# TensorE's order within a tick of a hand-woven schedule: front work ahead of the attention core

## The chip, the core and the metric

The kernel runs on one core of one Trainium2 chip. The metric is device microseconds of one execution. A core has five engines that matter here: TensorE (PE in the rows: matrix multiplication and transposes into PSUM banks), VectorE (DVE), ScalarE (ACT), GpSimd (POOL) and SyncE (SP, which issues DMAs). Each engine works through its own list of instructions in the order in which the program writes them; semaphores order them between engines.

## What is computed

Six residual layers on `x` of 8 batches x 1024 tokens x 256 channels, each on a layer norm of `x`:

```python
x = x + 0.5 * ffn0(layernorm(x))      # time mixing, sigmoid gate * (relu(k)^2 @ Wv)
x = x + linear_attn(layernorm(x))     # 16 heads of 16, k normalised, causal, running state
x = x + 0.5 * ffn0(layernorm(x))
x = x + 0.5 * expert_ffn(layernorm(x))  # x @ W plus the low-rank expert with the top route
x = x + attn(layernorm(x))            # 16 heads of 16, rotary, causal softmax
x = x + 0.5 * expert_ffn(layernorm(x))
```

## The kernel before

Every batch is cut into two half batches of 512 tokens, c = 0 and c = 1. The work on a batch has three parts that run as a pipeline over the batches:

- **front**: the first four layers and the projections of the softmax attention, for one half batch (`front_pe`, `front_act`, `front_dve`, `front_pool`, `front_sp`);
- **core**: the softmax attention's scores, exponentials and values, heads in groups of four, one transposed score unit per step (`core_pe` and its siblings);
- **tail**: the attention's output projection and the last layer (`tail_pe` and its siblings), q = 2 and 3 for the two half batches.

All of it is written out by hand. The function `weave` is called once per engine. It walks over 1164 ticks; front and tail are Python generators that issue a piece of work per tick, and the core is called with a step number in four ticks of every five. Front work of batch b starts in tick 120b + 4 for c = 0 and 120b + 26 for c = 1, so 120 ticks are one batch. Below, F0 and F1 are what the front of c = 0 and c = 1 issues in a tick, and T what the tails issue. The core's step has three parts on TensorE (`core_pe`):

- part 0: `tscore`, two transposed score matmuls of the next unit (L765; S below), and one `score`, a row of scores that only serves to find the maxima (L750; M below);
- part 1: `values` of a finished pair of units in every second step (L784; V below), or a second M in the others;
- part 2: now and then transposes of maxima (L807) or of outputs (L801).

ScalarE in a tick issues the exponentials of S first (L1310), then its share of the fronts. VectorE issues the reductions of M first (L1104, L1107; one tick later than TensorE writes M), then fronts, with the second M's reduction between them. Three rules couple the engines:

- S of a unit needs both exponentials of the unit before (`exp_done`), since each of its two banks is used by one unit at a time;
- M takes one of two banks and waits until VectorE has reduced the one before the last (`r_used`);
- front and tail take turns at three banks (`f_take`): each new one waits until the engine that evicts it has freed the third bank before. L1212, L1216, L1194 to L1196, L1201 (ScalarE) and L911 (VectorE) are such evictions, of the linear attention (L567, L574, L587, L598, L615, L622 on TensorE).

L898 to L884 on VectorE is a reciprocal square root in twelve small steps, once per half batch. L518, L527 and L536 are the first FFN's matmuls, L497 transposes of normalised tokens, L561 a projection, L852 and L1143 mixes of a token with the one before.

Of the kernel before, what the change touches and what calls it, by code (L numbers as in the profile page):

```python
# [24 lines left out]
NC = T // CH  # L25
# [31 lines left out]
def macaron(nc, a, out):  # L57
    ctx = ExitStack()
    with ctx:
# [126 lines left out]
        with nc.allow_non_contiguous_dma(reason="small weights, once"), nc.Block() as block:  # L186
            @block.sync
            def _(sp):
                def load(dst, src):
                    sp.dma_start(dst, src).then_inc(w_in, 16)  # L190

                for i, w in enumerate((a["L0_ffn_W_r"], a["L0_ffn_W_k"], a["L0_ffn_W_v"], a["L1_attn_Wq"], a["L1_attn_Wk"],
                                       a["L1_attn_Wv"], a["L1_ffn_W"], a["L1_attn_Wo"])):
                    load(raw[:, i], w.rearrange("(k p) c -> p k c", p=P))
                load(wqkv[:], a["L0_attn_W_qkv"].rearrange("(k p) c -> p k c", p=P))
                load(wo0[:], a["L0_attn_W_o"].rearrange("(k p) c -> p k c", p=P))
                for c in range(NC):
                    sp.dma_start(x[:, 4 * c:4 * c + 4], a["L0_attn_x"][0].rearrange("(t p) c -> p t c", p=P)[:, 4 * c:4 * c + 4]).then_inc(w_x[c], 16)
# [225 lines left out]
        if True:  # L424

            with nc.Block() as block:
# [38 lines left out]
                def xq(q):  # L465
                    return x[:, 4 * q:4 * q + 4] if q < NC else xt[:, q - NC]

                def weave(core, front, tail, lag=0):

                    live = []  # L470
                    for tick in range(NTICK):
                        for b in range(NB):
                            for c in range(NC):
                                if F_AT[b][c] == tick:
                                    live.append((c, front(c, b)))
                                if G_AT[b][c] == tick:
                                    live.append((NC + c, tail(NC + c, b)))
                        live.sort(key=lambda v: v[0])
                        at = CORE_TICKS.get(tick - lag)
                        if at is not None:  # L480
                            core(at, 0)
                        for q in range(2 * NC):
                            for k, gen in live:
                                if k == q:
                                    next(gen, None)
                            if at is not None and q < NC:
                                core(at, 1 + q)

# [317 lines left out]

                @block.tensor
                def _(pe):  # L810
                    weave(core_pe, front_pe, tail_pe)

# [304 lines left out]
                @block.vector  # L1119
                def _(dve):  # L1120
                    weave(core_dve, front_dve, tail_dve, 1)
# [196 lines left out]
                @block.scalar  # L1318
                def _(act):
                    weave(core_act, front_act, tail_act)  # L1320
# [160 lines left out]
                for n in range(2 * NG * NB):  # L1481
                    at = SX - LEAD + n * NTU // 2 - 4
                    if n >= NSLOT:
                        at = max(at, SX + NTU * ((n - NSLOT) // 2 + 1))
# [118 lines left out]
```

## Time and profile before

| | us |
|---|---|
| median of 3 runs (lowest, highest) | 2963.05 (2957.84, 2965.12) |
| the profiled execution | 2963.63 |
| its span, first to last instruction | 2961.9 |
| TensorE busy with matmuls | 2640.6 (89%) |
| VectorE, ScalarE, GpSimd busy | 1862.2, 1230.0, 754.6 |
| mean granted TensorE clock, share of full speed | 0.930 |

Busy time is the union of an engine's instructions. What TensorE loses stands in the idle time before its instructions, and in stretches at the lower of its two clock levels (1.2 and 2.4 GHz).

### The profile page before, as it was taken

Reading aid. Unit: us, or ns where it says so; the run is one execution under the profiler, and the core shown is the slowest. Engines: PE = TensorE matmul, PEld = TensorE weight load, DVE = VectorE, ACT = ScalarE, POOL = GpSimd, SP = SyncE. Lnnn points to the kernel's source line nnn. Section 1 sums busy time; section 2 is a strip of 40 time slices with the busy share of each in tenths; the row PEclk is TensorE's granted clock in tenths of the full one; section 3 lists DMA queues with packets and bytes.
Section 4 is the critical chain, followed back from the end, with each engine's and each line's share of the span. In section 5 each row is a group of like instructions: output and inputs, shape, how many; then the busy total and the mean of one; then the engine's idle time right before and its main releaser. Section 6 shows DMA issues by size and latency. Waiting matters only on the chain.

```text
span 2961.9 us, 45503 instructions
## 1 busy us (share of the span) xinstructions
PE 2640.6 (89%) x15278; PEld 1740.0 (59%) x15278; DVE 1862.2 (63%) x5534; ACT 1230.0 (42%) x2802; POOL 754.6 (25%) x1283
## 2 busy tenths in 40 slices
PE   4885899899999999899999999989998999998986
PEld 3563666456655666466665666556664666555644
DVE  5544667666677567666667666675676666766642
ACT  1321244444444444444444444444444444444452
POOL 2321232223222232223322232222322233211111
PEclk8996899989999999999999899999999999999998
DMA  2015103411333113411134113331134121443211
GB/s 59 1 46 134 23 17 80 115 41 25 70 91 98 39 41 82 129 49 45 38 96 123 40 27 68 93 95 45 35 78 123 52 52 23 100 119 76 64 38 47
DMA packets 137423, 193.97 MB, mean 65 GB/s; under 512 B 49439, under 2 KB 111214, under 8 KB 127854
## 3 DMA queue, kind: packets, MB, share of 16 engines
q1 hardware_dynamic: 131808, 190.89, 25.9%
q8 instruction: 129, 2.11, 0.3%
q10 hardware_dynamic: 5390, 0.18, 0.1%
q14 instruction: 96, 0.79, 0.1%
HBM read 122.34 MB, written 67.63 MB: 64 GB/s over the span
## 4 chain that ended last, share of the span: by engine, by line
PE 71%; DVE 16%; DMA 4%; issue 3%; ACT 3%; POOL 2%; SPq 1%; DVEq 0%; ACTq 0%; POOLq 0%
PE bank L765 9%; PE bank L784 9%; PE bank L750 8%; PE bank L587 5%; PE bank L678 4%; PE bank L518 4%; PE bank L567 4%; PE bank L527 3%; PE bank L536 3%; PE bank L692 3%; DVE bank L1104 3%; PE bank L622 2%; PE bank L497 2%; PE bank L633 2%; PE bank L561 2%
## 5 line engine op out<-in xcount | busy, mean ns | idle before, releaser
L1310 ACT ACTIVATE pexp<-bank 128x512 f32<-128x512 f32 (+3 forms) x1536 | 675.8, 497 | 555.1 <-PE bank L765 554.9
L1104 DVE CUSTOM_DVE_ANT_0 bank<-bank,maskneg 128x256 f32<-128x256 f32 (+3 forms) x1024 | 484.9, 511 | 294.1 <-PE bank L750 291.5
L765 PE MATMUL bank<-stq,stk 128*128 128x512 f32 (+3 forms) x1536 | 558.6, 435 | 58.0 <-ACT pexp L1310 54.9
L750 PE MATMUL bank<-stk,stq 128*128 128x512 f32 (+3 forms) x1536 | 512.8, 399 | 100.1 <-DMA stk<-k_halves 31.3
L765 PEld LDWEIGHTS bank<-stq,stk 128*128 128x128 f32 x1536 | 274.5, 200 | 344.3 <-ACT pexp L1310 210.4
L1107 DVE TENSOR_REDUCE mxa<-bank 128x1 f32<-128x512 f32 x512 | 348.7, 685 | 133.2 <-PE bank L750 128.4
L1458 POOL TENSOR_SCALAR_AFFINE_SELECT pexp<-pexp 128x256 f32<-128x256 f32 x512 | 214.3, 425 | 743.0 <-ACT pexp L1310 742.6
L750 PEld LDWEIGHTS bank<-stk,stq 128*128 128x128 f32 x1536 | 288.2, 203 | 184.5 <-issue 120.6
L784 PE MATMUL bank<-pexp,vsm 128*32 128x512 f32 (+3 forms) x3072 | 360.9, 544 | 5.7 <-POOL pexp L1458 5.5
L1376 POOL TENSOR_SCALAR_AFFINE_SELECT arena<-arena 128x512 f32<-128x512 f32 x128 | 78.5, 638 | 416.3 <-ACT arena L1212 416.3
L587 PE MATMUL bank<-arena 32*128 32x256 f32 x1024 | 158.0, 428 | 17.2 <-DVE arena L911 14.2
L1327 POOL TENSOR_SCALAR varep<-mv 128x4 f32<-128x4 f32 x96 | 22.6, 235 | 488.6 <-DVE mv L822 488.6
L1129 ACT COPY xnT<-bank 128x512 f32<-128x512 f32 x160 | 88.8, 602 | 140.3 <-PE bank L497 140.1
L518 PE MATMUL bank<-arena,wk 128*128 128x256 f32 x512 | 141.0, 425 | 6.5 <-DVE arena L852 6.4
L497 PE MATMUL bank<-ident,arena 128*128 128x128 f32 x768 | 119.4, 306 | 30.7 <-DVE arena L828 29.9
L587 PEld LDWEIGHTS bank<-arena 32*128 32x128 f32 x1024 | 95.2, 198 | 69.8 <-issue 51.7
L497 PEld LDWEIGHTS bank<-ident,arena 128*128 128x128 f32 x768 | 101.3, 159 | 54.5 <-DVE arena L828 34.7
L1432 POOL TENSOR_TENSOR arena<-arena 128x1024 f32<-128x1024 f32 x32 | 75.8, 2368 | 224.1 <-DVE arena L1026 224.1
L784 PEld LDWEIGHTS bank<-pexp,vsm 128*32 128x32 f32 x3072 | 63.5, 112 | 117.5 <-issue 89.8
L911 DVE TENSOR_TENSOR arena<-bank,mask 128x512 f32<-128x512 f32 x128 | 82.2, 683 | 77.0 <-PE bank L587 77.0
L518 PEld LDWEIGHTS bank<-arena,wk 128*128 128x128 f32 x512 | 108.3, 217 | 37.5 <-DVE arena L852 10.8
L1150 ACT ACTIVATE arena<-bank 128x512 f32<-128x512 f32 x64 | 38.3, 598 | 207.0 <-PE bank L518 207.0
(186 smaller groups left out, 4204.3 us busy)
## 6 DMA issues: line engine op xcount, KB each, us to landing
stq<-q_halves SPq DMA_DIRECT2D x128, 256.0 KB
arena<-rope_table SPq DMA_DIRECT2D x8, 2048.0 KB
q_halves<-arena SPq DMA_DIRECT2D x32, 512.0 KB, 3.0
k_halves<-arena SPq DMA_DIRECT2D x32, 512.0 KB, 2.8
stk<-k_halves SPq DMA_DIRECT2D x64, 256.0 KB
stk<-k_halves SPq DMA_DIRECT2D x128, 128.0 KB
v_rows<-arena SPq DMA_DIRECT2D x16, 544.0 KB, 4.1
vsm<-v_rows SPq DMA_DIRECT2D x16, 544.0 KB, 3.8
```

Source lines behind the costliest of these rows:

```text
L497: last = nc.tensor.transpose(bk[:, t * P:(t + 1) * P], src[:, t, k * P:(k + 1) * P], ident[:])
L518: last = mm(bk[:, m * D:(m + 1) * D], wk0[:, k, m * P:(m + 1) * P], xmA[:, h, k], start=k == 0, stop=k == KT - 1)
L567: last = mm(bk, xn[:, k, j * P:(j + 1) * P], wqkv[:, k, D:3 * D], start=k == 0, stop=k == KT - 1)
L587: last = mm(bks[i][:, k * D:(k + 1) * D], khT[rows, k, j * P:(j + 1) * P], qbd[rows, j % 2, k], start=k == 0, stop=k == KT - 1, skip_group ...
L678: mm(bk[:, i * D:(i + 1) * D], xn[:, k, t * P:(t + 1) * P], wf1[:, k], start=k == 0, stop=False)
L750: last = mm(bk[:, col:col + n], stq[b_][:, h % 2, qb * P:(qb + 1) * P], stk[b_][:, h % 2, k0:k0 + n], start=True, stop=True)
L765: mm(ps(j)[:, 0:n], stk[b_][:, j, kb * P:(kb + 1) * P], stq[b_][:, j, (c + 1) * CH - n:(c + 1) * CH], start=True, stop=True).then_inc(s["t ...
L784: last = mm(ps(2)[HP * j:HP * (j + 1), CH - n:CH], vsm[:, kb, at:at + HP], pexp[:, (u - 1 + j // 2) % NPX, j % 2, 0:n], start=kb == 0, sto ...
L1104: last = nc.vector.tensor_tensor_reduce(out=sc, in0=sc, in1=maskneg[:, CH - n:CH], scale=1.0, scalar=LOWEST, op0=ALU.add, op1=ALU.max, acc ...
L1107: last = nc.vector.reduce_max(dst, sc, AX)
L1310: nc.scalar.activation(pexp[:, u % NPX, j, 0:n], ps(j)[:, 0:n], ACT.Exp, scale=DK ** -0.5).then_inc(s["exp_done"], 1)
L1458: nc.gpsimd.affine_select(out=v, in_=v, compare_op=ALU.is_ge, fill=0.0, base=0, pattern=[[0, 2], [1, P]], channel_multiplier=-1).then_inc( ...
```

## The change

TensorE's `weave` gets `behind=1`. In a tick its order was part 0, F0, part 1, F1, part 2, T (q = 2), T (q = 3). It becomes F0, part 0, F1, part 1, T (q = 2), part 2, T (q = 3). All other engines call `weave` as before.

```diff
-                def weave(core, front, tail, lag=0):
+                def weave(core, front, tail, lag=0, behind=0):
...
                         at = CORE_TICKS.get(tick - lag)
-                        if at is not None:
+                        if at is not None and not behind:
                             core(at, 0)
                         for q in range(2 * NC):
                             for k, gen in live:
                                 if k == q:
                                     next(gen, None)
-                            if at is not None and q < NC:
-                                core(at, 1 + q)
+                            if at is not None and q < NC + behind:
+                                core(at, 1 + q - behind)
...
                 @block.tensor
                 def _(pe):
-                    weave(core_pe, front_pe, tail_pe)
+                    weave(core_pe, front_pe, tail_pe, behind=1)
```

The first place is TensorE in ticks 24 and 25 of batch 4's front: L567 is F0 of tick 24, L574 F0 of tick 25, L497 F1 of tick 25. Before:

```order
L765 MATMUL bank<-stq,stk 128x512 x2
L750 MATMUL bank<-stk,stq 128x512
L567 MATMUL bank<-wqkv,xnT 128x512 x2
L750 MATMUL bank<-stk,stq 128x256 x2
L765 MATMUL bank<-stq,stk 128x512 x2
L750 MATMUL bank<-stk,stq 128x512
L574 MATMUL bank<-ident,arena 128x128 x4
L784 MATMUL bank<-pexp,vsm 32x512 x4
L497 MATMUL bank<-ident,arena 128x128 x8
```

The same two ticks of the changed kernel:

```order
L567 MATMUL bank<-wqkv,xnT 128x512 x2
L765 MATMUL bank<-stq,stk 128x512 x2
L750 MATMUL bank<-stk,stq 128x512
L750 MATMUL bank<-stk,stq 128x256 x2
L574 MATMUL bank<-ident,arena 128x128 x4
L765 MATMUL bank<-stq,stk 128x512 x2
L750 MATMUL bank<-stk,stq 128x512
L497 MATMUL bank<-ident,arena 128x128 x8
L784 MATMUL bank<-pexp,vsm 32x512 x4
```

L567 and L574 have moved ahead of their tick's S and M, and L497 ahead of V. (In the trace a float32 matmul stands as two rows, so L567 x2 is x4 there.)

The second place is TensorE in ticks 28 and 29, where L587 with L598 is F0 and L518 is F1 of tick 29. Before:

```order
L765 MATMUL bank<-stq,stk 128x512 x2
L750 MATMUL bank<-stk,stq 128x512
L587 MATMUL bank<-arena 128x256 x4
L784 MATMUL bank<-pexp,vsm 32x512 x4
L765 MATMUL bank<-stq,stk 128x384 x2
L750 MATMUL bank<-stk,stq 128x512
L587 MATMUL bank<-arena 128x256 x4
L598 MATMUL bank<-arena 128x128 x2
L750 MATMUL bank<-stk,stq 128x512
L518 MATMUL bank<-arena,wk 128x256 x4
```

The same ticks of the changed kernel:

```order
L587 MATMUL bank<-arena 128x256 x4
L765 MATMUL bank<-stq,stk 128x512 x2
L750 MATMUL bank<-stk,stq 128x512
L784 MATMUL bank<-pexp,vsm 32x512 x4
L587 MATMUL bank<-arena 128x256 x4
L598 MATMUL bank<-arena 128x128 x2
L765 MATMUL bank<-stq,stk 128x384 x2
L750 MATMUL bank<-stk,stq 128x512
L518 MATMUL bank<-arena,wk 128x256 x4
L750 MATMUL bank<-stk,stq 128x512
```

Between the two L587 there is now S, M and V of tick 28, and before it was V of tick 28 with S and M of tick 29.

The third place is TensorE in ticks 37 and 38 (L615, L622, L587 are F0 of tick 37, which has no core step; L587 and L598 are F0 of tick 38). Before:

```order
L615 MATMUL bank<-arena 128x128 x2
L622 MATMUL bank<-arena 32x128 x16
L587 MATMUL bank<-arena 128x256 x4
L765 MATMUL bank<-stq,stk 128x512 x2
L750 MATMUL bank<-stk,stq 128x128
L750 MATMUL bank<-stk,stq 128x384
L587 MATMUL bank<-arena 128x256 x4
L598 MATMUL bank<-arena 128x128 x2
```

The same ticks of the changed kernel:

```order
L615 MATMUL bank<-arena 128x128 x2
L622 MATMUL bank<-arena 32x128 x16
L587 MATMUL bank<-arena 128x256 x8
L598 MATMUL bank<-arena 128x128 x2
L765 MATMUL bank<-stq,stk 128x512 x2
L750 MATMUL bank<-stk,stq 128x128
L750 MATMUL bank<-stk,stq 128x384
```

The two L587 now follow each other and stand as one row.

## Rows read from the trace of the kernel before

**Rows 1.** TensorE's waits: total us, times, longest us.

```profile
PE bank L765 <- ACT pexp L1310: 54.9, 68, 2.2
```

**Rows 2.** TensorE's timeline, ticks 24 to 29: start, us, instruction, idle before.

```profile
1338.08 1.88 PE L567 MATMUL bank<-wqkv,xnT 128*128 128x512 f32 x4
1339.39 0.80 PE L750 MATMUL bank<-stk,stq 128*128 128x256 f32 x2
...
1340.73 0.64 PE L574 MATMUL bank<-ident,arena 128*128 128x128 f32 x4
...
1346.96 0.98 PE L765 MATMUL bank<-stq,stk 128*128 128x512 f32 x2 [2.16 <-ACT pexp L1310]
...
1349.53 1.94 PE L784 MATMUL bank<-pexp,vsm 128*32 128x512 f32 x8
1351.40 0.96 PE L765 MATMUL bank<-stq,stk 128*128 128x384 f32 x2
...
1352.56 1.13 PE L587 MATMUL bank<-arena 32*128 32x256 f32 x8
...
1354.50 1.97 PE L518 MATMUL bank<-arena,wk 128*128 128x256 f32 x8
...
2385.63 1.06 PE L765 MATMUL bank<-stq,stk 128*128 128x512 f32 x2 [2.16 <-ACT pexp L1310]
```

**Rows 3.** ScalarE's timeline in the same ticks.

```profile
1340.05 0.39 ACT L1194 ACTIVATE arena<-bank 128x256 f32<-128x256 f32 x1 [1.10 <-PE bank L567]
...
1345.09 1.33 ACT L1143 ACTIVATE arena<-xnT,mu 128x512 f32<-128x512 f32 x2
1346.32 1.07 ACT L1310 ACTIVATE pexp<-bank 128x512 f32<-128x512 f32 x2
...
1353.77 1.07 ACT L1212 COPY arena<-bank 128x512 f32<-128x512 f32 x2 [0.71 <-PE bank L587]
```

**Rows 4.** VectorE's timeline in the same ticks.

```profile
1344.17 0.30 DVE L1104 CUSTOM_DVE_ANT_0 bank<-bank,maskneg 128x128 f32<-128x128 f32 x1 [2.20 <-PE bank L750]
...
1344.90 0.19 DVE L898 TENSOR_SCALAR kvar<-kvar 128x64 f32<-128x64 f32 x1
...
1348.13 0.23 DVE L884 SCALAR_TENSOR_TENSOR krs<-arena,krs 128x64 f32<-128x64 f32 x1
...
1351.74 1.27 DVE L911 TENSOR_TENSOR arena<-bank,mask 128x512 f32<-128x512 f32 x2
```

**Rows 5.** TensorE's timeline, ticks 34, 38 and 60.

```profile
1375.09 1.89 PE L536 MATMUL bank<-wv,arena 128*128 128x256 f32 x8
...
1385.00 0.74 PE L765 MATMUL bank<-stq,stk 128*128 128x512 f32 x2
...
1385.96 1.13 PE L587 MATMUL bank<-arena 32*128 32x256 f32 x8
...
1458.51 1.06 PE L784 MATMUL bank<-pexp,vsm 128*32 128x512 f32 x8
1459.51 1.13 PE L587 MATMUL bank<-arena 32*128 32x256 f32 x8
```

**Rows 6.** Timelines of ScalarE and VectorE, the evictions in ticks 35, 38 and 60.

```profile
1373.82 0.37 ACT L1216 COPY arena<-bank 128x256 f32<-128x256 f32 x1 [1.43 <-PE bank L622]
...
1385.10 1.29 DVE L911 TENSOR_TENSOR arena<-bank,mask 128x512 f32<-128x512 f32 x2 [1.38 <-PE bank L587]
...
1457.93 1.28 DVE L911 TENSOR_TENSOR arena<-bank,mask 128x512 f32<-128x512 f32 x2
```

**Rows 7.** TensorE's timeline, waits in ticks 10, 19, 69 and 103.

```profile
1286.97 0.47 PE L750 MATMUL bank<-stk,stq 128*128 128x512 f32 x1 [1.28 <-DVE mxa L1104]
...
1311.77 0.99 PE L765 MATMUL bank<-stq,stk 128*128 128x512 f32 x2 [0.56 <-ACT pexp L1310]
...
1478.04 0.48 PE L750 MATMUL bank<-stk,stq 128*128 128x256 f32 x2 [1.14 <-DVE mxa L1104]
...
1562.48 0.67 PE L765 MATMUL bank<-stq,stk 128*128 128x256 f32 x2 [0.56 <-ACT pexp L1310]
```

## The prediction

> **What bounds the kernel now.** I read the waits first, then three stretches of the timeline of one batch, engine by engine. Times below are of the batch whose front part starts at 1254.2 us (batch 4); "tick 25" is the 25th tick of its front part. F0 and F1 are the front work of the first and second half batch in a tick, S the two transposed scores (L765), M the score rows (L750), V the values (L784).
>
> TensorE is the engine that the others follow; what it loses is its own waits. The list of waits [rows 1] puts the exponentials first: 68 waits before L765. They are of two kinds. Most stand in ticks in which neither half batch has front work; there the order within a tick has nothing to swap, and the change leaves them. The others stand in ticks that do have an F0 or F1. The largest of these is 2.16 us before S at 1346.96 [rows 2]; there are six of that length, one in each of the batches 2 to 7, the last at 2385.63. The reader should see in [rows 3] what it waits for: ScalarE runs L1143, a front step of the second half batch, for 1.33 us, and only then, at 1346.32, the exponentials. The scores that those read stand ahead of the M whose reduction DVE's L1104 began at 1344.17 [rows 4], so they were ready two us earlier. ScalarE kept ready work behind front work, because it works in the order written.
>
> **The change, part by part.** No instruction is added or removed, and ScalarE, VectorE, GpSimd and the queues keep their order: exponentials (or reductions) first in a tick, front work after. Only TensorE is turned: F0, S, M, F1, V or second M. The tails move past the y and maxima transposes alone, few and short; I take that as nothing, since they run on the same engine back to back.
>
> *Gains.* A wait of S or M in a tick whose F0 now runs first, or of V or M behind F1, is hidden if that front work is ready. Per batch I find four [rows 7]: 1.28 (M in tick 10, F0 of 1.9 us), 0.56 (S, tick 19, L561), 1.14 (second M, tick 69, behind F1's transposes), 0.56 (S, tick 103: F1 of tick 101 runs earlier, and with it ScalarE's copies). Sum 3.5 us. The lower bound is zero, if the same engine is late again one tick on; I take all of it, because the front work in these ticks is as long as the wait or longer.
>
> *Loss A, ticks 24 to 29.* F0 of tick 24 (L567) now runs before S. It holds TensorE from 1338.08 to 1339.39 [rows 2], so S of tick 24 and its exponentials start 1.3 us later. ScalarE's three copies of the last kv tile (L1194 first, 0.39 each [rows 3]) stand behind those exponentials. In the row they began when L567 ended, 1340.05. Now: S at 1338.5, exponentials about 0.7 us later for 1.1 us, copies until about 1341.2. F0 of tick 25 (L574) needs them; it ends near 1341.3, where it ended before (1340.73 + 0.64). But S and M of tick 25, 0.7 us ahead of it until now, are still to come. Loss 0.7.
>
> M of tick 26 then comes 0.7 later, and 0.4 more because F0 of tick 26 (L574) goes first: 1.1 us. DVE's L1104 waited 2.20 us for just this M [rows 4], and from there DVE works without a pause: twelve small steps from L898 at 1344.90 to L884 at 1348.13, then reductions and mixes, until L911 at 1351.74. All of that shifts by 1.1. F0 of tick 29 (L587, 1352.56) needs the bank that the first L911 frees, so it starts near 1353.7. Before, S and M of tick 29 (1351.40 to 1352.56, 1.16 us) had run while DVE got there; now they stand behind. Loss so far 1.1 + 1.2 = 2.3 (the 0.7 is inside the 1.1). The wait of 2.16 at tick 28 is gone, and a longer one has taken its place one tick on.
>
> Then F1 of tick 29 (L518, 1354.50) takes a bank that ScalarE's L1212 (1353.77) frees. L1212 will stand behind the exponentials of S of tick 29, which now follows F0. F0 over at 1355.2, exponentials until 1356.8, first copy 1357.3; TensorE is ready at 1356.4. Loss 1.0. Stretch A: 3.3 us.
>
> *The clock here.* Right behind the 2.16 us wait the granted clock is at its lower level, 1.2 GHz: L784 takes 1.94 us at 1349.53 [rows 2] against 1.06 at 1458.51 [rows 5]. The Trainium skill's page "TensorE: Matmul & The Clock Gate", section "Why this matters for your kernels", advises to leave no long idle gaps between matmul bursts, because the clock drops. The trace agrees with it here; by that advice alone, hiding this wait would win 2.16 + 0.88 = 3.0 us a batch. By the rows of ScalarE and DVE the gap does not go away but moves, and I keep +3.3.
>
> *Loss B, ticks 34 to 38.* F1 of tick 34 (L536) at 1375.09 takes the bank that L1216 (1373.82) frees [rows 5, 6]; the copy now stands behind exponentials that follow F0, and is over near 1375.4, when TensorE has been ready since 1374.8: 0.6. In tick 38, S and M (1385.00 to 1385.96) filled the time in which L911 (1385.10, first half 0.65) freed the bank for L587. Tick 37 has no core part, so the two F0 now stand back to back and TensorE waits some 0.8 for the same L911, S and M still to come: 0.8. Together 1.4.
>
> *Loss C, tick 60.* F1 (L587, 1459.51) had V (1458.51, 1.0 us) ahead of it; its L911 began at 1457.93, behind a reduction [rows 5, 6]. That reduction's scores now follow F1 of tick 59, so L911 comes some 0.7 later, F1 starts about where it did, and V is behind it: 0.9.
>
> For A, B and C the bounds are nothing, where the consumers catch up, and these figures; I take the figures because each consumer's row stands directly behind an exponential or a reduction.
>
> Sum per batch: 3.3 + 1.4 + 0.9 - 3.5 = +2.1 us. Front work lies beside core work in seven batches (1 to 7; batch 0 ends its front before the core starts). 7 x 2.1 = +15. The profiled execution took 2963.63 us, its span 2961.9; the median of the runs is 2963.05, so the profile stands for them. Forecast 2978 us.
>
> **Rivals.** A change within 0.3% (about 9 us) can't be told from none here.
>
> *Faster: the hidden wait wins.* Place: ticks 25 to 29. If F0 of tick 25 isn't held, and DVE reaches L911 no later than 1351.74, then A is no loss but a gain of 2.16 and 0.88 for the clock. Price: -3.0 - 3.5 + 1.4 + 0.9 = -4.2 us a batch, 2934 us. The forecast turns when A costs less than 1.2 a batch. For it: the gap before 1346.96 and the row at the lower clock are there to win. The advice of the clock page named above points the same way. Against it: DVE's unbroken work from 1344.17.
>
> *No change.* The turned order is nearly the old one with the halves swapped: between two S there is still one F0 and one F1. If losses B and C vanish because the stall in A lets ScalarE and DVE catch up, 3.3 - 3.5 = -0.2 a batch: 2962 us. If in addition the 1.28 of tick 10 is not won, it is +1.1 a batch: 2971.
>
> *Slower by more.* The wait in tick 29 is then some 4.5 us (TensorE at it from about 1349.2), twice the old one. If the lower clock then holds for the work behind it, matmuls stretch as L784 did, 1.94 to 1.06: an estimate for 2.4 us of work is 2.0 us more. If the four gains are given back too, it is 7 x (5.6 + 2.0) = +53, 3017 us.
>
> **How the numbers follow.** Forecast (2973 to 2998): 0.46. Slower by more (above 2998): 0.12. No change (2954 to 2972): 0.18. Faster: 0.24, most of it between 2930 and 2954. So faster 0.24, same 0.18, slower 0.58. The range for 8 in 10 has to reach into the faster case and into the slow one: 2936 to 3006; the forecast's own range is 2973 to 2998.
>
> **What would show it.** Right: the 2.16 us wait before L765 in tick 28 is gone; a wait of 3 us or more stands before L587 in tick 29, ended by DVE L911; the list of waits shows L765 behind ScalarE well below 54.9, and L587 behind L911 well above the present few. L574 waits for L1196 in tick 25, L518 and L536 for L1212 and L1216. The M wait of 1.28 in tick 10 and that of 1.14 in tick 69 are gone. Wrong: L911 near its old place within the tick, F0 without waits, batches shorter than the old ones. The time would come out above the sum if the tails wait too, and below it if waits are won in ticks that I passed over.

## The result, and the profile after

The changed kernel takes 3072.82 us (median of 4 runs, 3064.46 to 3079.56), the kernel before 2964.09: a ratio of 1.0367, 95% interval 1.0329 to 1.0404. That is 109 us slower, where 15 were forecast; the time lies above the range of 2936 to 3006.

| profiled execution, us | before | after |
|---|---|---|
| time | 2963.63 | 3064.46 |
| span | 2961.9 | 3062.7 |
| TensorE busy | 2640.6 | 2676.2 |
| mean granted TensorE clock | 0.930 | 0.921 |

TensorE does the same matmuls in both, so its 35.6 us of additional busy time and 65 us of additional waiting make up the 101 us. The clock has two levels, 1.2 and 2.4 GHz (0.50 and 1.00 in the rows), so the mean tells how long it was at the lower one: 2 x (1 - 0.930) of 2961.9 is 415 us before, 2 x (1 - 0.921) of 3062.7 is 484 us after. In 69 us more at half clock, work takes at most 35 us longer. That is about as much as the additional busy time, though not all of it is clock: ticks 34 to 45 below are busy 1.3 us longer at full clock.

TensorE's waits in the profile after (total us, times, longest us), to be laid beside [rows 1]:

```profile
PE bank L587 <- DVE arena L911: 60.2, 33, 6.3
PE bank L765 <- ACT pexp L1310: 37.1, 56, 1.9
...
PE bank L574 <- ACT arena L1196: 7.3, 9, 1.0
...
PE bank L518 <- ACT arena L1212: 5.1, 6, 0.8
...
PE bank L536 <- ACT arena L1216: 3.0, 6, 0.5
```

The waits for exponentials fell from 54.9 to 37.1, as the change would have it; the waits of front work for its evictions rose far more. Where a batch became longer shows in a cut of batch 4 at the ticks 0, 24, 34, 45, 62, 90, 105 and 120. First before, then after; the second column is the length, then each engine's busy time with its instructions, the granted clock, the DMA share and GB/s.

```profile
1254.20:1337.20 83.00, 76.79 (x396) 54.14 (x396) 54.64 (x187) 34.22 (x85) 17.00 (x31) 0.92 0.26 62
1337.20:1371.40 34.20, 31.92 (x198) 20.77 (x197) 20.41 (x55) 17.13 (x36) 14.48 (x25) 0.95 0.11 34
1371.40:1404.50 33.10, 33.10 (x271) 22.95 (x269) 22.59 (x64) 13.01 (x33) 9.91 (x19) 1.00 0.25 54
1404.50:1462.80 58.30, 54.62 (x393) 36.48 (x391) 37.62 (x104) 28.31 (x63) 19.57 (x32) 1.00 0.11 22
1462.80:1535.70 72.90, 67.03 (x388) 45.97 (x388) 51.38 (x157) 33.04 (x75) 17.80 (x29) 0.98 0.41 99
1535.70:1567.90 32.20, 28.83 (x142) 17.01 (x143) 22.82 (x76) 11.83 (x33) 7.73 (x17) 0.89 0.42 104
1567.90:1595.50 27.60, 26.27 (x127) 13.71 (x125) 18.93 (x51) 15.21 (x29) 5.92 (x5) 1.00 0.47 139
```

```profile
1294.80:1376.90 82.10, 74.29 (x395) 52.93 (x396) 54.49 (x187) 34.17 (x85) 17.07 (x31) 0.96 0.27 63
1376.90:1416.20 39.30, 32.89 (x198) 22.09 (x196) 20.42 (x56) 16.92 (x36) 14.49 (x25) 0.91 0.10 29
1416.20:1452.70 36.50, 34.42 (x273) 22.62 (x270) 21.41 (x61) 12.68 (x33) 9.88 (x19) 1.00 0.22 49
1452.70:1516.10 63.40, 57.35 (x392) 37.62 (x390) 38.52 (x106) 28.82 (x64) 19.89 (x33) 0.95 0.10 20
1516.10:1590.00 73.90, 67.97 (x388) 46.18 (x388) 51.13 (x155) 32.55 (x72) 17.68 (x27) 0.98 0.41 98
1590.00:1626.70 36.70, 33.17 (x142) 20.10 (x143) 22.74 (x76) 11.92 (x33) 7.71 (x17) 0.77 0.37 92
1626.70:1653.20 26.50, 25.69 (x126) 13.41 (x124) 19.12 (x50) 15.21 (x29) 5.93 (x5) 1.00 0.49 145
```

By stretch: -0.9, +5.1, +3.4, +5.1, +1.0, +4.5, -1.1; together 17.1 us of 341.3. The predicted losses A, B and C lie in the second, third and fourth stretch. The sixth, ticks 90 to 105, had no loss in the sum at all, and there the granted clock fell from 0.89 to 0.77.

Batch 4, from which the prediction was read, is the fastest of the batches 3 to 7 of before. Its ticks 24 to 34 take 34.2 us, but in the batches 3, 5, 6 and 7 the same work takes 37.2 with more of it at half clock. So here are the same stretches, cut at the same instructions and added up over the batches 2 to 7, in which the whole front of the first half batch lies beside the core:

| ticks | before, us | after | longer by | TensorE idle, longer by |
|---|---|---|---|---|
| 0 to 24 | 476.9 | 469.8 | -7.1 | +2.2 |
| 24 to 34 (loss A) | 217.3 | 239.9 | +22.6 | +24.8 |
| 34 to 45 (loss B) | 198.0 | 218.9 | +20.9 | +12.5 |
| 45 to 62 (loss C) | 363.2 | 387.4 | +24.3 | +16.7 |
| 62 to 90 | 438.3 | 444.1 | +5.9 | +3.2 |
| 90 to 105 | 193.0 | 218.1 | +25.1 | +4.2 |
| 105 to 120 | 165.8 | 159.2 | -6.5 | -3.1 |

That is 85 us, 14.2 a batch; the other 16 of the 101 lie ahead of batch 2 and behind batch 7.

Loss A on TensorE after, ticks 25 to 29, beside [rows 2]:

```profile
1381.07 0.33 PE L574 MATMUL bank<-ident,arena 128*128 128x128 f32 x1 [1.02 <-ACT arena L1196]
...
1385.46 1.13 PE L587 MATMUL bank<-arena 32*128 32x256 f32 x8
1386.94 0.98 PE L765 MATMUL bank<-stq,stk 128*128 128x512 f32 x2 [0.35 <-ACT pexp L1310]
...
1393.25 1.54 PE L587 MATMUL bank<-arena 32*128 32x256 f32 x8 [4.09 <-DVE arena L911]
...
1397.86 3.35 PE L518 MATMUL bank<-arena,wk 128*128 128x256 f32 x8 [0.84 <-ACT arena L1212]
```

and on VectorE, beside [rows 4]:

```profile
1385.33 0.30 DVE L1104 CUSTOM_DVE_ANT_0 bank<-bank,maskneg 128x128 f32<-128x128 f32 x1 [2.18 <-PE bank L750]
...
1389.08 0.69 DVE L1107 TENSOR_REDUCE mxa<-bank 128x1 f32<-128x512 f32 x1
1389.69 2.21 DVE L852 SCALAR_TENSOR_TENSOR arena<-xnT,mu,arena 128x512 f32<-128x512 f32 x2
1391.83 0.68 DVE L1107 TENSOR_REDUCE mxa<-bank 128x1 f32<-128x512 f32 x1
1392.43 1.27 DVE L911 TENSOR_TENSOR arena<-bank,mask 128x512 f32<-128x512 f32 x2
```

The wait of 2.16 before S is down to 0.35, and 4.09 stand before L587 one tick on. VectorE is never idle from 1385.33 to 1392.43, 7.1 us (7.6 before). L518, behind a wait that is twice the old one, now runs at half clock: 3.35 us instead of 1.97. The bank that L911 evicts was written by the L587 that ended at 1386.59, 5.8 us earlier: the eviction stands behind work that is queued ahead of it. The Trainium skill, page "Perfetto Trace Analysis", section "Tensor Engine Instruction (MATMUL, LD_WEIGHTS)", says that ScalarE, VectorE and GpSimd take their instructions strictly in order; these rows agree.

Losses B (L536 in tick 34, L587 in tick 38) and C (L587 in ticks 57 and 60) on TensorE after:

```profile
1420.20 1.97 PE L536 MATMUL bank<-wv,arena 128*128 128x256 f32 x8 [0.50 <-ACT arena L1216]
...
1432.06 1.13 PE L587 MATMUL bank<-arena 32*128 32x256 f32 x8 [0.87 <-DVE arena L911]
...
1500.51 1.13 PE L587 MATMUL bank<-arena 32*128 32x256 f32 x8 [1.47 <-DVE arena L911]
...
1511.19 1.13 PE L587 MATMUL bank<-arena 32*128 32x256 f32 x8 [1.11 <-DVE arena L911]
```

Before, L587 in tick 57 had waited 0.87 for L911; the three others had not waited.

### The profile page after: what moved, and what is told of

Read it like the earlier page. It is cut to its first block and busy times, and to the rows that moved or that the text cites. A ratio compares the mean times of both kernels' runs of the same rounds, so it can differ in the third digit from the quotient of the medians.

```text
span 3062.7 us, 45503 instructions
## 1 busy us (share of the span) xinstructions
PE 2676.2 (87%) x15278; PEld 1758.4 (57%) x15278; DVE 1857.3 (61%) x5534; ACT 1227.4 (40%) x2802; POOL 755.5 (25%) x1283
## 3 DMA queue, kind: packets, MB, share of 16 engines
q1 hardware_dynamic: 131808, 190.89, 25.1%
## 5 line engine op out<-in xcount | busy, mean ns | idle before, releaser
L1104 DVE CUSTOM_DVE_ANT_0 bank<-bank,maskneg 128x256 f32<-128x256 f32 (+3 forms) x1024 | 485.6, 511 | 457.0 <-PE bank L750 453.6
L750 PE MATMUL bank<-stk,stq 128*128 128x512 f32 (+3 forms) x1536 | 513.1, 399 | 93.1 <-DMA stk<-k_halves 31.7
L765 PE MATMUL bank<-stq,stk 128*128 128x512 f32 (+3 forms) x1536 | 554.8, 431 | 38.5 <-ACT pexp L1310 37.1
L750 PEld LDWEIGHTS bank<-stk,stq 128*128 128x128 f32 x1536 | 286.8, 202 | 175.3 <-issue 110.2
L784 PE MATMUL bank<-pexp,vsm 128*32 128x512 f32 (+3 forms) x3072 | 354.0, 534 | 6.3 <-POOL pexp L1458 5.5
L587 PE MATMUL bank<-arena 32*128 32x256 f32 x1024 | 158.5, 428 | 67.1 <-DVE arena L911 60.2
L587 PEld LDWEIGHTS bank<-arena 32*128 32x128 f32 x1024 | 98.7, 198 | 111.9 <-issue 85.0
L518 PE MATMUL bank<-arena,wk 128*128 128x256 f32 x512 | 144.6, 436 | 11.6 <-DVE arena L852 6.4
L497 PE MATMUL bank<-ident,arena 128*128 128x128 f32 x768 | 120.4, 307 | 35.1 <-DVE arena L828 34.0
L1327 POOL TENSOR_SCALAR varep<-mv 128x4 f32<-128x4 f32 x96 | 22.6, 235 | 475.3 <-DVE mv L822 475.3
L518 PEld LDWEIGHTS bank<-arena,wk 128*128 128x128 f32 x512 | 110.6, 222 | 47.9 <-DVE arena L852 22.0
L497 PEld LDWEIGHTS bank<-ident,arena 128*128 128x128 f32 x768 | 100.3, 159 | 57.2 <-DVE arena L828 42.2
L536 PE MATMUL bank<-wv,arena 128*128 128x256 f32 x512 | 122.3, 383 | 3.1 <-ACT arena L1216 3.0
L527 PE MATMUL bank<-wr,arena 128*128 128x256 f32 x512 | 122.6, 383 | 0.7
```

The costliest lines, as they stand in the source:

```text
L497: last = nc.tensor.transpose(bk[:, t * P:(t + 1) * P], src[:, t, k * P:(k + 1) * P], ident[:])
L518: last = mm(bk[:, m * D:(m + 1) * D], wk0[:, k, m * P:(m + 1) * P], xmA[:, h, k], start=k == 0, stop=k == KT - 1)
L527: last = mm(bk[:, i * D:(i + 1) * D], xmB[:, p, k, i * P:(i + 1) * P], wr0[:, k], start=k == 0, stop=k == KT - 1)
L536: last = mm(bk[:, i * D:(i + 1) * D], kact[:, p, k, i * P:(i + 1) * P], wv0[:, k], start=k == 0, stop=k == KT - 1)
L587: last = mm(bks[i][:, k * D:(k + 1) * D], khT[rows, k, j * P:(j + 1) * P], qbd[rows, j % 2, k], start=k == 0, stop=k == KT - 1, skip_group ...
L750: last = mm(bk[:, col:col + n], stq[b_][:, h % 2, qb * P:(qb + 1) * P], stk[b_][:, h % 2, k0:k0 + n], start=True, stop=True)
```

## The experiments

All of them change TensorE's order (one also that of the consumers) by a list of pieces per tick: p0 to p2 are the core's parts 0 to 2, q0 to q3 are F0, F1 and the tails. The runs are called e1 to e14. The changes in time are against the kernel before as it was run beside each of them.

```diff
+                OLD = "p0 q0 p1 q1 p2 q2 q3".split()
+                NEW = "q0 p0 q1 p1 q2 p2 q3".split()
-                def weave(core, front, tail, lag=0):
+                def weave(core, front, tail, lag=0, order=lambda tick: OLD):
...
+                        for piece in order(tick - lag):
+                            if piece[0] == "p":
+                                if at is not None:
+                                    core(at, int(piece[1]))
+                            else:
+                                for k, gen in live:
+                                    if k == int(piece[1]):
+                                        next(gen, None)
```

### The two halves of the change

F0 alone (run e1):

```diff
+                F0 = "q0 p0 p1 q1 p2 q2 q3".split()
+                    weave(core_pe, front_pe, tail_pe, order=lambda tick: F0)
```

> TensorE alone, order F0, S with M, V, F1, maxima and output transposes, T, T: only F0 has moved. Theory (each front matmul that is moved ahead must wait for an eviction that still stands behind the exponentials or reductions of its own tick, and the clock follows the gaps): the waits of ticks 25, 29, 35 and 38 come back (L574 some 1.0, L587 some 4, L587 some 0.8), those of ticks 53 to 60 do not, since they are of F1; about 6 us of gaps and 2 to 3 us of clock a batch, so 3010 to 3035 us. Rival 1 (the loss comes from F1 ahead of V and of the transposes): below 2985. Rival 2 (both moves are needed for it, because the late S only hurts when V is late too): 2960 to 2975.

Measured: 3038.05 us, ratio 1.0265 (1.0241 to 1.0290). Slightly above the theory's interval, and clearly against both rivals. Waits of L587 for L911: 49.2 us in all. In the profiled execution (span 3047.1) TensorE idles 58 us longer than before and is busy 27 us longer.

F1 alone (run e2):

```diff
+                F1 = "p0 q0 q1 p1 p2 q2 q3".split()
+                    weave(core_pe, front_pe, tail_pe, order=lambda tick: F1)
```

> TensorE alone, order S with M, F0, F1, V or second M, transposes, T, T: only F1 has moved. Theory: the waits of ticks 57 and 60 before L587 (1.5 and 1.1) and of L807 in tick 61 (0.7) come, those of ticks 25 and 29 before F0 do not; 2 to 3 us a batch with the clock, so 2975 to 2990 us. Rival 1 (F1 carries the loss): above 3025. Rival 2 (the two moves hurt only together): 2955 to 2970.

Measured: 3025.54 us, ratio 1.0212 (1.0186 to 1.0237). The theory missed, and the first rival's bound was met. L587 waits only 25.6 us for L911, but the mean granted clock is the lowest of all runs:

```profile
core 0: 3022.8 us, clock 0.912
```

2 x (1 - 0.912) of 3022.8 is 532 us at the lower level, 117 more than before. Half of it, 58 us, would be nearly the whole loss of 61 in the span. TensorE is busy 47 us longer and idles 14 us longer. So moving F1 costs mostly clock, moving F0 mostly waits. The two halves together lose 75 + 63 = 138 us, more than the 109 of the whole change, so their losses don't simply add.

### The consumers turned as well

```diff
+                    weave(core_pe, front_pe, tail_pe, order=lambda tick: NEW)
+                    weave(core_dve, front_dve, tail_dve, 1, order=lambda tick: NEW)
+                    weave(core_act, front_act, tail_act, order=lambda tick: NEW)
```

> TensorE in the changed order, and ScalarE and VectorE turned the same way: in a tick the front work of the first half batch first, then exponentials or reductions, then the second half's. Theory (the loss is a mismatch: TensorE hands over front work first, the consumers take core work first): the long wait before L587 for L911 in tick 29 falls from 4.1 to under 2, and the time falls back by more than half, to 2950 to 3010 us. Rival (the turned order itself costs: exponentials and reductions now stand behind long front steps, S and M wait for those instead): the waits of L765 for L1310 and of L750 for L1104 and L1107 grow by 8 us a batch or more, and the time stays above 3040.

Measured (e3): 3007.08 us, ratio 1.0152 (1.0135 to 1.0170). The wait of tick 29 before L587, which was 4.09:

```profile
1368.95 1.13 PE L587 MATMUL bank<-arena 32*128 32x256 f32 x8 [1.41 <-DVE arena L911]
```

So more than half of the loss, 65 us of 109, goes when ScalarE and VectorE take front work first as TensorE delivers it. In ticks 24 to 34 of batch 4 the mismatch is the whole loss: they take 32.2 us here, 34.2 before and 39.3 in the whole change. Over the profiled execution, however, TensorE's idle time falls only from 386.5 to 370.0 us; the larger part is busy time, 2635.4 us instead of 2676.2, at a clock of 0.936. Some of the rival holds as well: the list of waits of this run has 42.3 us (45 times) for M waiting for L1104 where the same row of before (L750 behind mxb) has 11.2 (29 times).

### Where it is lost: the ticks one stretch at a time

```diff
+ e4:  order=lambda tick: OLD if 24 <= (tick - 4) % 120 <= 61 else NEW
+ e6:  order=lambda tick: NEW if 24 <= (tick - 4) % 120 <= 29 else OLD
+ e13: order=lambda tick: NEW if 30 <= (tick - 4) % 120 <= 45 else OLD
+ e14: order=lambda tick: NEW if 50 <= (tick - 4) % 120 <= 61 else OLD
```

> TensorE in the changed order, but in ticks 24 to 61 of every batch in the order of before. Theory (the gaps of the linear attention's ticks, and the clock behind them, are the loss): 13 of the 17 us a batch go, so 2980 to 3000 us, and L587 waits for L911 as before (some 14 us in all instead of 60). Rival (the loss of clock is spread, and the moved order costs everywhere alike): it goes in proportion to the ticks, a third of 109 us, so about 3035.

Measured: 2996.93 us, ratio 1.0118 (1.0094 to 1.0141): 34 us are left, so about 75 of the 109 belong to ticks 24 to 61. L587 waits 14.8 us for L911, as expected. TensorE's idle time is 332.4 us, near the 321.3 of before, but the clock stays at 0.921, as in the whole change: what is left is mostly clock, and that part of the theory, that the clock behind those ticks goes with them, did not hold.

> The order of before, and the changed order only in the ticks 24 to 29 of every batch (loss A of the prediction alone). Prediction's term: 3.3 us a batch, 2987 us. Theory (A costs what its waits show, some 3.6 to 4.2 us a batch of gaps, and nothing is caught up behind it): 2985 to 2996 us, with L587 waiting about 4 us for L911 in tick 29. Rival (ScalarE and VectorE catch up in the ticks behind, or the delay hides the wait of tick 50): below 2978.

Measured: 2997.78 us, ratio 1.0110 (1.0067 to 1.0152), 33 us, with the same 4.09 in tick 29. Nothing is caught up behind it: ticks 34 to 45 take 33.0 us in every batch, as before.

> The order of before, and the changed order in the ticks 30 to 45 of every batch alone (loss B of the prediction). Prediction's term: 1.4 us a batch, 2975 us. Theory (the stretch of ticks 34 to 45 is 3.4 us longer in the changed kernel, with the clock at its higher level, so it is waits): 17 to 27 us over before, 2982 to 2992 us. Rival (the waits stand there only because loss A pushes VectorE and ScalarE late): within 9 us of before.

Measured: 3001.02 us, ratio 1.0128 (1.0102 to 1.0154), 38 us: more than the theory. In the stretch itself it is as in the whole change, 36.4 us against 33.1 before:

```profile
1387.90:1424.30 36.40, 34.33 (x272) 22.58 (x269) 21.36 (x61) 12.67 (x33) 9.86 (x19) 1.00 0.22 49
```

> The order of before, and the changed order in the ticks 50 to 61 of every batch alone (loss C of the prediction). Prediction's term: 0.9 us a batch, 2971 us. Theory (six waits of ticks 53 to 61, 3.2 us a batch of idle, and the lower clock behind tick 50): 20 to 38 us over before, 2985 to 3003 us; the parts (24 to 29, 30 to 45, 50 to 61) then add up to the 75 us that the changed order costs within ticks 24 to 61. Rival (as above, only behind A and B): within 9 us of before.

Measured: 3005.21 us, ratio 1.0141 (1.0113 to 1.0170), 42 us, also above. From tick 45 to 62 batch 4 takes 63.1 us against 58.3 before and 63.4 in the whole change.

So each stretch gets its waits by itself and needs no other stretch for them: over the batches 2 to 7, TensorE idles longer in its own stretch by 24.9 us (e6), 12.4 (e13) and 18.0 (e14), and by 24.8, 12.5 and 16.7 in the whole change. What the clock adds differs: the ticks 45 to 62 are 15.7 us longer in e14 and 24.3 in the whole change. The three medians, moreover, add up to 113 us, not 75. In each of these runs the clock is lower than before in stretches that nobody turned too (ticks 24 to 34 of e13 and e14 among them), so whole-run times of parts don't add.

### The four gains

```diff
+                    weave(core_pe, front_pe, tail_pe, order=lambda tick: NEW if (tick - 4) % 120 in (10, 19, 69, 103) else OLD)
```

> The order of before, and the changed order only in the ticks 10, 19, 69 and 103 of every batch, where the prediction had counted gains of 3.5 us a batch. By the prediction's term: about 2940 us. Theory now (a wait that is hidden there comes back within a few ticks, because the engine that was late is late again): within 8 us of the kernel before, and new waits stand in ticks 11 and 16 to 18 and at tick 99 or 104. Rival (the waits come back only because the ticks in between are turned too): below 2950.

Measured (e5): 2952.94 us, ratio 0.9957 (0.9935 to 0.9980): 12 us faster, half of the 24 of the prediction's term and a little more than the theory now allowed. The wait of 1.28 in tick 10 of batch 4 is gone; behind it there is

```profile
1303.43 0.47 PE L750 MATMUL bank<-stk,stq 128*128 128x256 f32 x2 [0.51 <-DVE mxa L1104]
1304.66 1.09 PE L497 MATMUL bank<-ident,arena 128*128 128x128 f32 x8 [0.76 <-DVE arena L828]
...
1306.65 0.47 PE L750 MATMUL bank<-stk,stq 128*128 128x512 f32 x1 [0.44 <-DVE mxa L1104]
...
1308.23 0.33 PE L669 MATMUL bank<-ident,dg 128*128 128x128 f32 x1 [0.76 <-DVE dg L999]
```

in ticks 16 to 18, 2.5 us, where only 0.5 stood in this batch. The wait is given back, since VectorE had not become any faster. So it is over the whole profiled execution (2942.87 us, the fastest of ten): TensorE idles 320.7 us in its span of 2941.1, and 321.3 before. What is won there is busy time, 20 us less, at a mean clock of 0.937 instead of 0.930.

### The clock: waits filled with work

Matmuls of zero weights are added where TensorE waits; they add nothing to the open bank of the values, so the output is the same. In the lists below z8 stands for eight of them, put before the piece that is named, and FILL_M puts some before an M.

```diff
+        fill = lambda n: [mm(ps(2)[:, 0:P], zcol[:].broadcast_to([P, P]), ident[:], start=False, stop=False) for _ in range(n * pv_open[0])]
...
+                FILL_M, Z = {0: 6, 18: 5, 81: 3}, {28: {'p0': 'z8'}, 90: {'p0': 'z7'}, 57: {'q1': 'z3'}}
...
+                    fill(FILL_M.get((NSU * g + i) % (NSU * NG), 0))
```

> The order of before, with matmuls of zero weights, which add nothing to the open values bank, put into five waits a batch: before M of ticks 0, 15 and 68 (6, 5 and 3 of them), before S of tick 28 (8) and of tick 90 (7), and before L587 of tick 57 (3), each sized a little under the wait. Theory (TensorE's lower clock comes from the idle stretches ahead of it): the waits read as busy, half or more of the lower-clock time behind them goes, and with it 40 to 100 us: 2865 to 2925 us. Rival (the clock falls whatever stands in the wait, or the added matmuls are late work of their own): 2955 us or more, with the lower-clock time still near 417 us.

Measured (e7): 2945.70 us, ratio 0.9942 (0.9916 to 0.9968). The clock rose as expected, from 0.930 to 0.957, which is 253 us at the lower level instead of 415; the time fell by only 19 us, not by 40 to 100; neither the theory nor its rival had that. Ticks 24 to 34 of the batches 4 and 5 show why. Before (batch 4 stands above), and filled:

```profile
1678.70:1715.90 37.20, 34.92 (x199) 22.75 (x198) 20.57 (x55) 17.12 (x36) 14.48 (x25) 0.86 0.11 31
```

```profile
1327.80:1362.00 34.20, 32.16 (x215) 22.18 (x214) 20.40 (x55) 17.12 (x36) 14.44 (x25) 1.00 0.11 34
1669.10:1703.30 34.20, 32.16 (x214) 22.20 (x213) 20.41 (x55) 17.12 (x36) 14.44 (x25) 1.00 0.11 34
```

In batch 5 the clock was low for longer (0.86), and keeping it up gives back 3.0 us. In batch 4 (0.95) it gives nothing: the length is 34.20 either way. What TensorE wins there, it waits for at tick 29:

```profile
1335.21 1.95 PE L170 MATMUL bank<-ident,zcol 128*128 128x128 f32 x16
1337.54 0.98 PE L765 MATMUL bank<-stq,stk 128*128 128x512 f32 x2 [0.38 <-ACT pexp L1310]
...
1343.13 1.13 PE L587 MATMUL bank<-arena 32*128 32x256 f32 x8 [1.54 <-DVE arena L911]
```

That is the prediction's sentence that the gap does not go away but moves, in the kernel before: L911 sets the time there.

> The changed order, with matmuls of zero weights in its waits: before L587 of tick 29 (16 of them), of tick 57 (5) and of tick 60 (4), before M of ticks 0, 15 and 68 (6, 5, 5) and before S of tick 90 (7). Theory (a third of the change's loss is clock, which follows the idle stretches): 2950 to 3020 us, and 50 to 90 us behind the filled order of before. Rival (the clock is no part of the loss): the distance to the filled order of before stays at 109 us or grows.

Measured (e8): 3025.61 us, ratio 1.0206 (1.0166 to 1.0246), with a clock of 0.955. The two filled orders are 80 us apart, the unfilled ones 109. With the clock nearly equal (0.957 and 0.955), some 80 us are not clock, and some 30 are. That is an estimate: the two orders are filled in different places, so more than the clock differs between them.

### Tick 93: one transpose of 0.33 us

```diff
+ e9:  order=lambda tick: F1 if (tick - 4) % 120 == 93 else OLD
+ e10: order=lambda tick: OLD if (tick - 4) % 120 == 93 else NEW
```

> The order of before, and F1 ahead of V in tick 93 of every batch alone: one transpose of 0.33 us (L669) and its wait for VectorE change places with V. Theory (the lower clock of ticks 93 to 97 in the changed kernel comes from that swap: a new wait stands a few microseconds behind those of ticks 90 and 91): the lower-clock time in ticks 90 to 97 grows by 25 to 50 us over the seven batches, the time by 12 to 25, so 2976 to 2990 us. Rival (so small a swap does nothing; the loss there comes from F1's long matmuls of ticks 95 and 96): within 8 us of the kernel before.

Measured (e9): 2982.71 us, ratio 1.0059 (1.0040 to 1.0078), 18 us. TensorE in tick 93 before:

```profile
1541.86 0.47 PE L750 MATMUL bank<-stk,stq 128*128 128x512 f32 x1 [0.26 <-DVE mxb L1104]
1542.26 0.85 PE L784 MATMUL bank<-pexp,vsm 128*32 128x384 f32 x8
1543.05 0.33 PE L669 MATMUL bank<-ident,dg 128*128 128x128 f32 x1
```

and in this run, followed by the stretch from tick 90 to 98 before, the same stretch in this run, and the part of it at the lower clock that is new (columns as above):

```profile
1553.48 0.27 PE L807 MATMUL bank<-ident,mxa 128*32 128x128 f32 x1 [0.82 <-DVE mxa L1104]
...
1554.25 0.47 PE L750 MATMUL bank<-stk,stq 128*128 128x512 f32 x1 [0.26 <-DVE mxb L1104]
1555.28 0.33 PE L669 MATMUL bank<-ident,dg 128*128 128x128 f32 x1 [0.56 <-DVE dg L999]
1555.54 1.50 PE L784 MATMUL bank<-pexp,vsm 128*32 128x384 f32 x8
```

```profile
1535.70:1552.10 16.40, 15.00 (x75) 9.48 (x75) 11.54 (x41) 5.78 (x18) 3.92 (x9) 0.90 0.19 67
```

```profile
1548.10:1566.30 18.20, 16.23 (x73) 10.34 (x74) 11.51 (x41) 5.87 (x18) 3.90 (x9) 0.81 0.17 61
1555.60:1559.00 3.40, 3.40 (x16) 1.93 (x15) 1.39 (x5) 1.65 (x7) 0.41 (x1) 0.50 0.05 12
```

V had covered the wait of L669. Now 0.56 us of idle follow on 0.82 and 0.26, and the granted clock falls to 0.50 from 1555.6 on: V takes 1.50 instead of 0.85. The stretch was 16.4 us before and is 18.2 now. Over the seven batches the time at the lower clock in it grew from 23.9 to 54.6 us, by 31 as the theory had it, and the stretch by 16.1 us, nearly the whole loss. (Elsewhere in that execution it is less, so that the whole shows only 8 us more at the lower clock, 423 against 415.) The Trainium skill, "TensorE: Matmul & The Clock Gate", section "Why this matters for your kernels", warns of long idle gaps between bursts of matmuls. The direction agrees. The one long wait here, 1.92 us at tick 90, stands in both kernels; what was added is a third short wait behind two others, and the measurement decides.

> The changed order, but in tick 93 of every batch the order of before. Theory: 12 to 25 us less than the changed kernel, 3045 to 3062 us, with the lower-clock time of ticks 90 to 97 back near that of before. Rival: no change, 3065 to 3080 us.

Measured (e10): 3046.69 us, ratio 1.0277 (1.0251 to 1.0302): the one tick put back wins 26 us. Both runs lie in the theory's intervals. The time at the lower clock in ticks 90 to 97 falls from 85.3 to 44.4 us, about two thirds of the way back to 23.9. The way there is not the same as in e9. In the batches 2 to 4 of the changed kernel L669 has no wait in tick 93; the clock is already low when it comes, since tick 90, and stays low for 13.7 us, where it is 6.8 with tick 93 put back (10.2 and 3.4 in the batches 5 and 6, which have a wait of 0.4 there). Why the clock stays low longer there is open.

### A faster order

```diff
+ e11: pick = lambda p: NEW if p in (10, 19, 69) else F1 if 45 <= p <= 49 or p >= 105 else OLD
+ e12: the same, and Z = {28: {'p0': 'z8'}, 57: {'q1': 'z3'}, 90: {'p0': 'z7'}}
```

> The order of before, with the changed order in ticks 10, 19 and 69 and F1 ahead of V or second M in ticks 45 to 49 and 105 to 119, the places where the traces of the changed kernel and of its halves were shorter than before (0.64 us a batch in 45 to 49, 1.09 in 105 to 115). Theory (these gains stand apart from each other): 12 us from the ticks 10, 19 and 69 and 12 from the others, 2935 to 2948 us. Rival (what is won is waited for again further on): 2950 to 2960 us.

Measured (e11): 2952.27 us, ratio 0.9958 (0.9941 to 0.9975). The rival: no more than the four ticks alone had given, so the pieces in 45 to 49 and 105 to 119 add nothing that can be told.

> The same as the pieces run, with matmuls of zero weights before S of tick 28 (8), before L587 of tick 57 (3) and before S of tick 90 (7). Theory (filled waits keep the clock up, and that gain stands apart from the moved pieces): 10 to 20 us below the pieces run, 2918 to 2938 us. Rival (what the clock gives, TensorE waits for elsewhere): within 6 us of the pieces run.

Measured (e12): 2937.28 us, ratio 0.9904 (0.9888 to 0.9919), 15 us below the pieces run, as the theory had it. This beats both kernels, by 28 us and by 136.

## Why the prediction was right in kind and wrong in size

The direction and the waits of the losses came as forecast. The step that failed is the sum: it took losses from three places only, counted the gains whole, and had no term for the clock. Here its terms, times seven batches, stand beside what the profiled executions show, in us; the measured column adds up to the 101 us between the two spans:

| term | forecast | measured |
|---|---|---|
| loss A, ticks 24 to 34 | +23.1 | +22.6 |
| loss B, ticks 34 to 45 | +9.8 | +20.9 |
| loss C, ticks 45 to 62 | +6.3 | +24.3 |
| ticks 90 to 105 (gain of tick 103) | -3.9 | +25.1 |
| other stretches (gains of ticks 10, 19, 69) | -20.9 | -7.7 |
| ahead of batch 2, behind batch 7 | none | +15.8 |

- **Loss A, right.** Every wait came where it was put: L574 waits 1.02 for a loss of 0.7, L587 4.09 (3 or more among the signs, some 4.5 in the rival "slower by more"), L518 0.84 (1.0), and the cause was VectorE's chain behind the later M. By the batch it is 3.8 us where 3.3 were forecast. That the total fits so well is partly luck: the sum counts seven batches, but the core starts only in tick 36 of batch 1's front, so that A can occur in six. Turned alone these ticks cost 33 us, because the clock falls behind them too (ticks 45 to 62 are 10 us longer in e6).
- **Loss B, under-sized.** L536 0.50 and L587 in tick 38 0.87 were forecast as 0.6 and 0.8. The stretch became 3.5 us longer in every batch, not 1.4: L598 and L633 wait another 0.6 together, and TensorE's busy time in it grew by 1.3 us at full clock. What that 1.3 is, is open.
- **Loss C, the loss that was mis-sized most.** 0.9 was set for one wait in tick 60, which measured 1.11. But the step looked at that tick alone. The same swap put 0.35 before L587 in tick 53, 0.29 before L598 in tick 54 and 0.71 before L807, and it lengthened the wait before L587 in tick 57 from 0.87 to 1.47; and the clock fell. The stretch became about 4 us longer a batch.
- **Gains, the premise that failed.** "I take all of it, because the front work in these ticks is as long as the wait or longer." The waits did vanish, but the late engine was late again in the next ticks, the case that the prediction had named as its lower bound. Turned alone, the four ticks won 12 us, not 24, and TensorE's idle time stayed as it was.
- **The clock and ticks 90 to 105, the term that was missing.** The forecast's sum had no term for the clock, on the ground that the idle time only moves. It moves, but where it moves to decides: a wait that lands behind others can cost a stretch at half clock on top. About a third of the loss, some 30 us, is clock by the estimate from e7 and e8. In ticks 90 to 105 the idle time grew by only 4.2 us and the time by 25.1; 18 to 26 us hang on tick 93 alone (e9, e10), which the prediction never looked at, because there the swap concerned one transpose of 0.33 us. The rival "slower by more" had a price for the clock, with a chance of 0.12, and was itself too small with 3017 us.
- **The tails, right.** They were taken as nothing. From tick 120 of batch 7 on, only tails lie beside the core, and the changed kernel takes 323.4 us there, 322.0 before.
- **Why those ticks.** The prediction followed the largest wait and its neighbours, in the batch that was least at half clock. The mechanism that it found (an eviction that stands behind exponentials or reductions of its own tick) can act in every tick in which front work moves ahead, and the sum took three places.

## What to carry over

When an engine's order is turned, list for every piece that moves ahead what it waits for and what used to cover that wait, in all ticks and down to the smallest instruction; a sample around the largest wait under-counts. Engines that work through lists in order are better turned together: the same order on the consumers took the loss from 109 to 44 us, though not below the kernel before. Read more than one batch, since the clock differs between batches that do the same work. And before a wait or a stretch at low clock is counted as a loss, ask which engine would make TensorE wait next: in ticks 24 to 34 of batch 4 a full clock won nothing.

## Not expected of the hardware

- In e9 the granted clock fell to 0.50 behind waits of 0.82, 0.26 and 0.56 us that stood within 3 us, with matmuls between them, in all of the batches 2 to 7. Before, without the last of them, it stayed up in the same place in each of these batches (0.85 us for the same V, not 1.50).
- Work that adds zeros keeps the clock up: 245 of these matmuls (490 rows in the trace) took the lower-clock time from 415 to 253 us, but bought only 19 us.
- Some stretches at half clock cost nothing: ticks 24 to 34 of batch 4 take 34.20 us with a clock of 0.95 and with 1.00, but 37.20 in batch 5 with 0.86.
